# Order of the first loads, and the split of the adjacency, in a two-layer graph kernel

**Profiler page.** One profiled execution on the slowest core, in us unless ns is written; L12 is line 12 of the kernel. 1 busy time (PEld: TensorE's weight loads), 2 busy tenths in 40 slices (PEclk: granted clock), 3 DMA queues, 4 the chain that ended last, 5 costly groups with the idle time before them and its releaser, 6 DMA issues.

```text
span 96.6 us, 3089 instructions; the slowest of 8 cores (95.1 to 96.6 us)
## 1 busy us (share of the span) xinstructions
PE 88.0 (91%) x1278; PEld 74.4 (77%) x1278; DVE 58.5 (61%) x223; ACT 40.7 (42%) x85; POOL 18.6 (19%) x39
## 2 busy tenths in 40 slices
PE   0998797998899899999999799999999999999990
PEld 0334336778786799998999747958999999999990
DVE  2270589777987893889898787503299075503221
ACT  6000689774841970017401449749366044300000
POOL 2000404130590089600000206314100000000000
DMA  1879999950000000000000000000000000000331
GB/s 60 225 215 282 302 321 331 312 200 12 10 0 0 0 7 0 0 7 0 3 7 3 0 0 0 7 0 0 7 0 0 7 0 0 7 0 0 86 87 52
DMA packets 3037, 6.15 MB, mean 64 GB/s; under 512 B 336, under 2 KB 1616, under 8 KB 3024
## 3 DMA queue, kind: packets, MB, share of 16 engines
q1 hardware_dynamic: 3024, 5.97, 20.4%
HBM read 5.44 MB, written 0.52 MB: 62 GB/s over the span
## 4 chain that ended last, share of the span: by engine, by line
PE 53%; DMA 15%; DVE 14%; SPq 6%; POOL 4%; ACT 3%; issue 2%; DVEq 0%
DMA A<-in_adj_dram 15%; PE psW L500 6%; PE psW L498 6%; PE psW L497 6%; SPq L199 5%; PE psT L497 3%; PE psT L500 3%; PE psT L498 3%; PE psY L497 3%; PE psY L500 3%; PE psY L498 3%; DVE ATl L736 3%; ACT Zh L305 2%; POOL AZh L223 2%; PE psY L513 1%
## 5 line engine op out<-in xcount | busy, mean ns | idle before, releaser
L500 PE MATMUL psW<-Zl,ATh 128*128 128x128 f16 x132 | 23.8, 219 | 0.0
L497 PE MATMUL psW<-Zh,ATh 128*128 128x128 f16 x132 | 23.8, 219 | 0.0
L498 PE MATMUL psW<-Zh,ATl 128*128 128x128 f16 x132 | 23.8, 219 | 0.0
L442 PE MATMUL psW<-idle_src,ident_bf 128*128 128x512 bf16 x37 | 11.6, 455 | 2.6 <-ACT ident_bf L327 2.6
L500 PEld LDWEIGHTS psW<-Zl,ATh 128*128 128x128 f16 x132 | 12.9, 98 | 0.1
L497 PEld LDWEIGHTS psW<-Zh,ATh 128*128 128x128 f16 x132 | 12.9, 98 | 0.0
L498 PEld LDWEIGHTS psW<-Zh,ATl 128*128 128x128 f16 x132 | 12.9, 98 | 0.0
L497 PE MATMUL psT<-Zh,ATh 128*128 128x128 f16 x72 | 12.5, 219 | 0.0
L498 PE MATMUL psT<-Zh,ATl 128*128 128x128 f16 x72 | 12.5, 219 | 0.0
L500 PE MATMUL psT<-Zl,ATh 128*128 128x128 f16 x72 | 12.5, 219 | 0.0
L287 ACT ACTIVATE ATh<-A,scale 128x1024 f16<-128x1024 f32 x8 | 9.0, 1144 | 6.8 <-DVE scale L704 6.8
(11 more groups left out here) (196 smaller groups left out, 205.8 us busy)
## 6 DMA issues: line engine op xcount, KB each, us to landing
A<-in_adj_dram SPq DMA_DIRECT2D x8, 512.0 KB, 11.7
x_in<-in_x_dram SPq DMA_DIRECT2D x2, 256.0 KB, 3.4
out_dram<-result SPq DMA_DIRECT2D x8, 64.0 KB, 1.7
w_in<-in_L_gnn_weight_dram SPq DMA_DIRECT2D x1, 448.0 KB, 15.0
w_in<-in_L_gnn_Ws_dram SPq DMA_DIRECT2D x1, 192.0 KB, 7.4
bias_b<-in_L_gnn_bias_dram SPq DMA_DIRECT2D x1, 64.0 KB, 14.5
```

The costliest lines, as they stand in the source:

```text
L442: nc.tensor.matmul(ps[:, :], ident_bf[:, :], idle_src[:, :], start=True, stop=True)
L497: nc.tensor.matmul(y_tile(p, t), h, z[:, k, :], start=first, stop=False)
L498: nc.tensor.matmul(y_tile(p, t), l, z[:, k, :], start=False, stop=False)
L500: last = nc.tensor.matmul(y_tile(p, t), h, zl[:, k, :], start=False, stop=(k == M - 1 and (p != 2 or t % 2 == 1)))
```

**Starting point.**

- time, median of 3 runs: 98.24 us (97.8 to 98.51)
- profiled execution: its own time: 98.63 us
- its span, slowest core: 96.6 us (others from 95.1)
- TensorE (PE) busy: 88.0 us, 91%
- VectorE (DVE) busy: 58.5 us, 61%
- ScalarE (ACT) busy: 40.7 us, 42%
- GpSimd (POOL) busy: 18.6 us, 19%
- granted TensorE clock, all cores: 1.0

**Reference program.**

```python
# x (8, 1024, 128) f32; adj (1024, 1024) f32
L = -(dinv[:, None] * A * dinv[None, :])      # A: adj without its diagonal, dinv: 1 / sqrt(row sums)
h = relu(layernorm(x))
x = x + h @ W[0] + (L @ h) @ W[1] + (2 * L @ (L @ h) - h) @ W[2] + bias
h = relu(layernorm(x))
# adj0 = adj1 = adj, here with its diagonal; seven weights v_0..v_6
x = x + h @ v[0] + sum_k (adj^k @ h) @ (v[k] + v[k + 3])     # k = 1, 2, 3
```

**Modification.** Block 0 is loaded ahead of `x`. Each block has nine columns in memory: column 0 is the diagonal tile as loaded, columns 1 to 8 are the others and a zeroed diagonal tile, which GpSimd makes from the loaded float32 tile. The split takes columns 1 to 8; column 0 is split later, each tile by itself. A scale is one operation that writes the top byte of the float. Every batch is one block, and the weights have their own. GpSimd normalises four tiles of `x`, ScalarE the other four. The order of all engines in the front changes with it. Later, the VectorE work on the second state stands ahead of the arithmetic for the scales of the second layer, and the transposes of that state stand a little earlier on TensorE.

```diff
-BATCHES = ((0,), (1,), (2,), (3,), (4, 5), (6, 7, 8))
+BATCHES = ((0,), (8,), (1,), (2,), (3,), (4,), (5,), (6,), (7,))
...
+            load_block(0)
             sp.dma_start(x_in[:, 0:Q, :], x[:, 0:Q, :]).then_inc(x_landed[0], 16)
             sp.dma_start(x_in[:, Q:M, :], x[:, Q:M, :]).then_inc(x_landed[1], 16)
-            load_block(0)
...
+            def zero_diagonal(r):
+                pool.wait_ge(adj_landed[r], 16)
+                nc.gpsimd.affine_select(out=A32[:, r, M, :], in_=A32[:, r, 0, :], compare_op=ALU.not_equal, fill=0.0, base=0,
+                                        pattern=[[-1, P]], channel_multiplier=1).then_inc(zeroed, 1)
...
-            for r in range(M):
-                zero_hi(r)
-                zero_lo(r)
-            pool.wait_ge(z_lo, M)
+            zero_diagonal(1)
+            normalise(range(0, 2))
+            zero_diagonal(2)
+            normalise(range(2, Q))
+            for r in range(3, M):
+                zero_diagonal(r)
+            pool.wait_ge(alpha_ready, 1)
...
             def adjacency_hi(r):
                 act.wait_ge(adj_landed[r], 16)
+                act.wait_ge(zeroed, r + 1)
                 act.wait_ge(scaled, batch_of(r) + 1)
-                nc.scalar.activation(ATh[:, r, :, :], A32[:, r, :, :], ACT.Copy,
+                nc.scalar.activation(ATh[:, r, 1:M + 1, :], A32[:, r, 1:M + 1, :], ACT.Copy,
                                      scale=scale[:, slot(r):slot(r) + 1]).then_inc(at_hi, 1)
...
+            adjacency_hi(0)
             deviation(0, slice(0, M))
-            adjacency_hi(0)
-            normalise(0, x_in, range(0, 3))
             adjacency_hi(1)
-            normalise(0, x_in, range(3, 5))
+            normalise(0, x_in, range(4, 6))
             adjacency_hi(2)
-            normalise(0, x_in, range(5, M))
+            normalise(0, x_in, range(6, 8))
             adjacency_hi(3)
             transposed(0, psW[2])
+            transposed(1, psW[3])
             adjacency_hi(4)
             adjacency_hi(5)
-            transposed(1, psW[3])
+            g_to_sbuf(0)
             adjacency_hi(6)
+            g_to_sbuf(1)
             adjacency_hi(7)
-            g_to_sbuf(0)
-            g_to_sbuf(1)
+            hw_to_sbuf(0)
+            hw_to_sbuf(1)
...
+            def root_byte(out_ap, in_ap, byte):
+                top = out_ap.bitcast(U8).rearrange("p (m b) -> p m b", b=4)[:, :, 3]
+                return nc.vector.tensor_scalar(top, in_ap.bitcast(I32), -(2.0 ** -25), byte, ALU.mult, ALU.add)
...
+            batch_maximum(0)
+            batch_scale(0)
             dve.wait_ge(x_landed[0], 16)
             statistics = [tile_statistics(t, x_in) for t in tiles(0)]
+            adjacency_lo(0)
             dve.wait_ge(x_landed[1], 16)
             statistics += [tile_statistics(t, x_in) for t in tiles(1)]
             norm_variance(range(M), statistics)
-            batch_maximum(0)
-            batch_scale(0)
-            norm_factors(0, slice(0, M))
             batch_maximum(1)
             batch_scale(1)
-            adjacency_lo(0)
             batch_maximum(2)
...
+            norm_factors(0, slice(0, M))
+            for r in range(1, M - 1):
+                batch_maximum(batch_of(r + 1))
+                low_head(r)
+                batch_scale(batch_of(r + 1))
+                low_rest(r)
...
             first_sum(0)
             first_sum(1)
+            for r in range(Q):
+                diagonal_lo(r)
...
-            product(1, M - 2, range(Q + 2))
-            pe.wait_ge(xn_act, M + 1)
+            pe.wait_ge(xn_act, Q + 1)
             pe.wait_ge(xn_dve, 1)
-            pe.wait_ge(xn_pool, 1)
+            pe.wait_ge(xn_pool, Q + 1)
             norm_transposes(2, psW[0])
-            product(1, M - 2, range(Q + 2, M))
+            product(1, M - 2, range(M))
...
-            for t in range(3, M):
+            hv_lo(3)
+            for r in range(Q, M):
+                diagonal_lo(r)
+            for t in range(4, M):
                 hv_lo(t)
```

More of the change, by code:

```diff
@@ L23 @@
 I32 = mybir.dt.int32
+U8 = mybir.dt.uint8
 ALU = mybir.AluOpType
@@ L38 @@
 EPS = 1e-5
-SCALE_FIELD = 189
-BATCHES = ((0,), (1,), (2,), (3,), (4, 5), (6, 7, 8))
+SCALE_BYTE = 102.4
+ROOT_BYTE = 94.9
+BATCHES = ((0,), (8,), (1,), (2,), (3,), (4,), (5,), (6,), (7,))
 def build(nc, x, adj_t, w0, bias, w1, out):
@@ L56, in sem @@
             return ctx.enter_context(nc.semaphore(name))
[L59 to L63, removed]
+        A32 = sb("A32", [P, M, M + 1, P])
+        ATh = sb("ATh", [P, M, M + 1, P], F16)
+        ATl = sb("ATl", [P, M, M + 1, P], F16)
         x_in = sb("x_in", [P, M, F])
@@ L102, in build @@
         gmax_bf = gmax[:, :].bitcast(BF16).rearrange("p (m h) -> p m h", h=2)
-        gpow, scale, back = (sb(n, [P, M + 1]) for n in "gpow scale back".split())
+        scale, back = (sb(n, [P, M + 1]) for n in "scale back".split())
         root_in, root, positive, rinv0, rinv, d0, d1, d2, dp, dinv, drho, dr2 = (
@@ L135, in build @@
         (w0_landed, w1_landed, bias_landed, out_landed, consts, ident_made, dve_step, w0_ready, w1_ready,
-         gram, gram_max, total, scaled, at_hi, at_lo, at_lo_last, zd_hi, zd_lo,
+         gram, gram_max, total, scaled, zeroed, at_hi, at_lo, diag_hi, diag_lo,
          ln_var, ln_sd, ln_shift, xn_act, xn_pool, xn_dve, xT_done, hT_hi, hT_lo,
-         w_hi, w_lo, w1_scaled, g_done, hw_done, hw_copied, g_copied, degrees, root_in_ready, root_ready, f_col, f_sum, z_scale,
+         w_hi, w_lo, w1_scaled, g_done, hw_done, hw_copied, g_copied, degrees, alpha_ready, root_in_ready, root_ready, f_col, f_sum, z_scale,
          b_squares, b_roots, b_cols, b_row_ps, b_row, b_bc_ps, b_bound_read,
@@ L141, in build @@
          result_made) = (sem(n) for n in """w0_landed w1_landed bias_landed out_landed consts ident_made dve_step w0_ready
-         w1_ready gram gram_max total scaled at_hi at_lo at_lo_last zd_hi zd_lo
+         w1_ready gram gram_max total scaled zeroed at_hi at_lo diag_hi diag_lo
          ln_var ln_sd ln_shift xn_act xn_pool xn_dve xT_done hT_hi hT_lo
-         w_hi w_lo w1_scaled g_done hw_done hw_copied g_copied degrees root_in_ready root_ready f_col f_sum z_scale
+         w_hi w_lo w1_scaled g_done hw_done hw_copied g_copied degrees alpha_ready root_in_ready root_ready f_col f_sum z_scale
          b_squares b_roots b_cols b_row_ps b_row b_bc_ps b_bound_read
@@ L173, in slot, with column @@
             return r
+        def column(t, k, zeroed):
+            if k == t:
+                return M if zeroed else 0
+            return k + 1 if k < t else k
         def batch_of(r):
@@ L219, in _, with normalise @@
                                     pattern=[[-1, P]], channel_multiplier=1).then_inc(ident_made, 1)
[L221 to L235, removed]
+            def zero_diagonal(r):
+                pool.wait_ge(adj_landed[r], 16)
+                nc.gpsimd.affine_select(out=A32[:, r, M, :], in_=A32[:, r, 0, :], compare_op=ALU.not_equal, fill=0.0, base=0,
+                                        pattern=[[-1, P]], channel_multiplier=1).then_inc(zeroed, 1)
+            def normalise(ts):
+                pool.wait_ge(ln_shift, 1)
+                for t in ts:
+                    nc.gpsimd.tensor_scalar(xn[:, t, :], x_in[:, t, :], rstd[:, t:t + 1], shift[:, t:t + 1],
+                                            ALU.mult, ALU.add).then_inc(xn_pool, 1)
+            zero_diagonal(0)
             pool.wait_ge(w0_landed, 16)
@@ L285, in adjacency_hi, with diagonal_hi @@
                 act.wait_ge(adj_landed[r], 16)
+                act.wait_ge(zeroed, r + 1)
                 act.wait_ge(scaled, batch_of(r) + 1)
-                nc.scalar.activation(ATh[:, r, :, :], A32[:, r, :, :], ACT.Copy,
+                nc.scalar.activation(ATh[:, r, 1:M + 1, :], A32[:, r, 1:M + 1, :], ACT.Copy,
                                      scale=scale[:, slot(r):slot(r) + 1]).then_inc(at_hi, 1)
+            def diagonal_hi(r):
+                nc.scalar.activation(ATh[:, r, 0, :], A32[:, r, 0, :], ACT.Copy,
+                                     scale=scale[:, slot(r):slot(r) + 1]).then_inc(diag_hi, 1)
             def transposed(call, ps):
@@ L349, in _ @@
                 split_hi(0, k, G[:, k, :], zw0[:, k:k + 1])
-            for i in range(Q):
-                hw_to_sbuf(i)
+            for r in range(M):
+                diagonal_hi(r)
             act.wait_ge(b_squares, 1)
@@ L421, in split_degrees @@
             def split_degrees(r):
-                others = [k for k in range(M) if k != r]
                 pe.wait_ge(at_hi, r + 1)
[L425 to L432, removed]
+                for c in range(1, M + 1):
+                    nc.tensor.matmul(deg_ps[:, r:r + 1], ATh[:, r, c, :], ones_16[:, :], start=(c == 1), stop=False)
                 pe.wait_ge(at_lo, r + 1)
-                for k in others:
-                    last = nc.tensor.matmul(deg_ps[:, r:r + 1], ATl[:, r, k, :], ones_16[:, :], start=False,
```

(119 more changed lines are left out.)

71 lines of the change are left out of this document (14 added, 57 removed).

**Forecast.** The prediction took the front's chain behind the last adjacency block as the bound, with ScalarE becoming its limit. The state scale moves from 31.28 to near 28.6 us, so 98.24 - 2.7 gives about 95.5 us, range 94.3 to 97.2.

**Effect.** Change in run time: +1.9%.

| | before | after |
|---|---|---|
| median | 98.38 us (97.8 to 98.6) | 100.5 us (99.83 to 102.25) |
| ratio, with its 95% interval | | 1.0187 (1.0132 to 1.0242) |
| span of the median core in the profiled execution | 95.85 us | 97.8 us |

The change makes the kernel 1.9% slower. The ratio leaves out slow executions, in which some cores show a lower granted clock and longer spans than the rest (here the one of 102.25 us), and is therefore smaller than 100.5 / 98.38. The first lines are from the page of the kernel after (slowest core; PEclk is the granted TensorE clock in tenths of full speed, one digit for each fortieth of the span); the core lines are its view of spans and clocks.

A forecast was written before the change was run, and what follows sets the result against it.

The forecast's parts named there:

- the loads stay as they are: Front: the loads keep their bytes and queue, so the last adjacency block still lands near 21.5 us.
- the last block sets the state scale, over a chain that is short and has ScalarE as its limit: Front, behind the last block's landing: last split ends near 25.2 us (26.68 before), state scale near 28.6, 2.7 us earlier.
- the row sums follow the last remainder in 0.2 us: End of the front: last remainder near 26.5 us, degrees near 26.7, state scale 1.9 us later.
- the diagonal columns fit into idle time: Later passes: the eight diagonal columns split again fit into idle time, so no cost was counted.
- the new order of the second layer brings little either way: Behind the state scale: second state ahead of scale arithmetic, transposes 18 matmuls earlier; little net gain of the 0.7 us wait.
- The strongest way to slower: GpSimd's normalisation between zeroings delays early splits; all gain lost plus 1.3 us, 99.5 us; slower by over 1% 0.05.

**Why the prediction was wrong.**

The forecast was 95.5 us (94.3 to 97.2); the kernel took 100.5, a ratio of 1.0187 to before where 0.97 was forecast. The main cause of the measured loss is work that the change puts on VectorE behind the front: from the operation that writes the first state's scale to the end it is 67.0 us on every core, 65.6 before. Of these 1.3 us, 0.7 come from four small remainders of diagonal columns and 0.6 from the new order of the second layer. The front, which was to bring 2.7 us, reaches that operation 0.6 us later at the median core (30.83 instead of 30.20 us), because its path no longer starts at the last load but at the first one and at the statistics of `x`.

- **That the loads stay as they are** was right for the last block (in memory at 20.5 us at the median core, 20.7 before, where 21.5 was assumed). But with the first block ahead of `x` in the queue, the second half of `x` lands at 7.5 to 9.5 us instead of 4.6 to 6.3, which the sum left out.
- **That the last block sets the state scale, over a chain that is short and has ScalarE as its limit** was the first step that failed, and the largest. The sum had the last split end near 25.2 us; at the median core it ended at 26.97 (25.90 before), on core 4 at 26.54, where the block lies ready for 2.8 us before its Gram product starts at 23.19. The path runs elsewhere. On the four cores at full clock the state scale starts 19.6 to 19.8 us behind the variance of `x`, while its distance to the last landing varies from 9.7 to 12.0 us; before, it was 9.4 to 9.8 us behind the last landing on every core. The variance in turn waits for the statistics of the second half of `x`, which stand on VectorE behind the remainder of the first block, and starts at 10.7 to 13.0 us instead of 6.4 to 7.8. From there the blocks follow in a round over three engines: each block's maximum stands behind the remainder of the block before it on VectorE, its Gram product behind the total of the block before it on TensorE, and ScalarE and VectorE wait for each other in turn, one block every 1.86 us at the end. I had costed the operations of one engine and not this round. From 18.5 to 28 us none of the three is full (of 9.5 us TensorE is busy 8.6, VectorE 8.3, ScalarE 8.0). No single edit freed it: with two blocks per scale step the way from the variance to the state scale stayed at 19.6 us; with the zeroed diagonals ahead of the normalisations on GpSimd it fell to 19.1.
- **That the row sums follow the last remainder in 0.2 us** was mis-sized: it was 0.9 us, since TensorE is in float32 products of 1 us. In the kernel before, GpSimd's zeroed copies held the row sums for as long; the change took that wait away and this one stood behind it. With the row sums ahead of the products the way from the last remainder to the state scale fell from 3.84 to 3.35 us.
- **That the diagonal columns fit into idle time** failed, at 0.7 to 0.8 us. Four operations of 0.34 us were placed where VectorE has little to do, but where GpSimd adds over 128x512 elements; they took 0.68 to 1.36 us each and put off the maximum that the second state's scale waits for. With them just ahead of the second state, where GpSimd is idle, the rest of the kernel took 66.2 instead of 67.0 us, and the ratio to before was 1.0121. The other four diagonal columns, split later, cost at most 0.1 us.
- **That the new order of the second layer brings little either way** failed at 0.6 us; the risk was named (the weights' remainder comes later and may hold the next products), but not priced. VectorE waits 1.0 us for the first result of the second pass, time that the scale arithmetic filled before, and does that arithmetic and the weights' remainder later, when it has no slack: the remainder of the transposed state ends 0.6 us later behind the second state's scale. With the old order back the rest took 66.4 us, the ratio was 1.014.
- **The strongest way to slower** (GpSimd's normalisations between the zeroings delay ScalarE) did occur: the split of block 2 waited 1.2 us for its diagonal and VectorE 1.5 us for the split. It was worth 0.5 us, not the whole gain.

That both costs behind the front go away together is shown up to the transposed state (both parts back at the length of before); a kernel with the whole stretch at 65.6 us was not made, since each new place of the diagonal remainders brought a wait of its own. What stays open is how the 0.6 us of the front divide. The normalisations between the zeroings and the place of the row sums are worth 0.5 us each, by themselves; the order of the loads, and the remainder of the first block ahead of the statistics of `x` on VectorE, were never varied alone, and the traces show the front waiting there. A kernel with those statistics ahead of that remainder would tell.

**What to carry to other kernels.**

Once the last load no longer bounds a stage, its path can start at the first load: before counting on the gain, write down for the first and the last block when each engine's program reaches it, not only how long its operations take. To find the path, compare cores: a mark from which the end of the stage has the same distance on every core points to it, and one whose distance varies by microseconds does not bound it. Work put into an engine's idle time can take more than its own duration (here 4.5 us for four operations of 0.34): look at what GpSimd runs there before placing VectorE work beside it. And where one mark separates the stages, span minus mark on eight cores told 0.1 us apart while whole-kernel times scattered by a microsecond.

**What the runs showed of the hardware.**

In these traces VectorE and GpSimd hold each other up, and small operations on VectorE suffer most. A remainder of 128x128 elements takes 0.34 us alone and 0.68 to 1.36 us beside GpSimd's additions of 1.3 us; an operation on 5x5 elements took 0.98 us in place of 0.22, and one on 128x8 elements (`alpha`) 1.12 us before the change and 0.22 after it, where GpSimd's additions start only behind it. Two GpSimd normalisations took 1.92 us beside VectorE's large remainders and 0.87 us otherwise. VectorE operations that read one operand from PSUM (the sums `R<-psW`, 0.34 us) were not longer in the same stretch. The Trainium skill (SBUF — State Buffer, "SBUF: two separate sides") says that the two engines share one pair of ports as an exclusive lock, taken for a whole instruction by whichever starts first, among others by VectorE operations with two SBUF inputs; the trace agrees: the four diagonal remainders end 1.28 us apart (at 35.59, 36.87, 38.15 and 39.42 us on core 4), each 0.15 us behind the end of a GpSimd operation.

The granted TensorE clock was at half for some microseconds of the front on one to four cores in each execution after the change, with 27 idle wide matmuls in the first 20 us instead of the 37 of before, and stayed at full level with eleven more of them at places where TensorE waited 0.5 to 0.9 us (on all cores in four executions, but for one core at 0.998). The kernel before showed a lower clock on one core in 3 of its 21 executions beside the experiments. Where it fell between 12 and 16 us, the core was none the slower (cores 2 and 7 of the kernel after: spans of 96.7 and 97.1 us, the two shortest). From 17 to 20 us it cost core 1 next to nothing (19.75 us from the variance of `x` to the state scale, where cores at full clock have 19.6 to 19.8), from 18.6 to 28.9 us it cost core 6 some 2.6 us (22.3 us), and that core was the slowest (100.5 us).
